# Narrower waits for weight loads, and an earlier row for both heads of a pair, in a two-layer macaron transformer

### Which function is being tuned?

```python
def _layernorm(x, axis=-1, eps=1e-5):
    m = jnp.mean(x, axis=axis, keepdims=True)
    v = jnp.var(x, axis=axis, keepdims=True)
    return (x - m) / jnp.sqrt(v + eps)
...
# L0_attn: 16 heads of 64
qkv = x @ W_qkv.T
scores = jnp.einsum('bhqd,bhkd->bhqk', q, k) * scale
weights = jax.nn.softmax(scores, axis=-1)
out = jnp.einsum('bhqk,bhkd->bhqd', weights, v)
out = out @ W_o.T + b_o
# L1_attn: linear attention, q, k, v of width 512, running state M
y_t = jnp.einsum('bij,bj->bi', M, q_t)
M = M + v_t[:, :, None] * k_t[:, None, :]
# L1_ffn: 8 gates; cnt weighs experts by how many gates pass 0.3
p = jax.nn.softmax(jnp.einsum('bsd,ed->bse', x, gate_W), axis=-1)
h = jnp.einsum('nd,ehd->neh', x2, expert_W)
final = jnp.einsum('neh,ne->nh', h, scale)
out = jnp.einsum('nh,dh->nd', final, out_W)
...
x = x + 0.5 * L0_ffn(ln(x));  x = x + L0_attn(ln(x));  x = x + 0.5 * L0_ffn(ln(x))
x = x + 0.5 * L1_ffn(ln(x));  x = x + L1_attn(ln(x));  x = x + 0.5 * L1_ffn(ln(x))
```

### What was edited?

The function `emit_ln` now returns, beside its last VectorE count, the count after each normalized chunk, the tag of its second broadcast and the count after the kept statistics. `efence` is a `guard()` taken before the layer norm of a sublayer. Weight loads behind the layer norm wait for `efence` and for the TensorE work emitted so far, in place of a full `guard()`. The buffer of the V weights is allocated ahead of the layer norm, and its first half is loaded there; the V matmuls of the first token tile wait for their own chunk. In the softmax attention, the logarithm rows of both heads are made and written to `rowbuf` before the second pass of the first head. A hook `MM_LINES` that stays None records lines in a build and adds no instruction.

```diff
             return Sdv.c
+            return {"done": (Sdv, Sdv.c), "xln": xtags, "b2": b2,
+                    "keep": keep_dv}
...  attn_l0
+                efence = guard()
                 xln = asb("axln", [128, DC * T], BF16)
-                emit_ln(xln)
+                wv_bf = asb("awv", [128, DC * 512], BF16)
+                chv = wchain()
+                def load_wv(vh, w0):
...
+                wv_tags = [load_wv(0, efence + [(Spe, Spe.c)]), None]
+                lnr = emit_ln(xln)
...
                         for vh in range(2):
-                            ch = wchain()
-                            for dc in range(DC):
-                                wv_tag = dma(
...
-                                    wait=(guard() if dc == 0 else ()))
+                            if vh == 1:
+                                wv_tags[1] = load_wv(1, [(Spe, Spe.c)])
+                            wv_tag = wv_tags[vh]
...
-                                            if ti == 0 and vh == 0:
-                                                wmm += guard()
+                                        if ti == 0 and vh == 0:
+                                            wmm = list(wmm) + \
+                                                [lnr["xln"][dc]]
...  attn_l0, second pass of a pair
+                            bslot = []
+                            for hh in range(2):
+                                dcol = d2t[:, 32 + hh * 16:48 + hh * 16]
+                                tsc("vector", dcol, ...)
+                                act(dcol, dcol, AF.Ln, ...)
+                                tsc("vector", dcol, dcol, -64.0, ...)
+                                with nc.psum_tensor(uid("abp"), ...) as bps:
+                                    transpose(bps[0:16, 0:128], dcol, ident_f, ...)
+                                    cp("vector",
+                                       trtmp[0:16, 128 * hh:128 * hh + 128],
+                                       bps[0:16, 0:128],
+                                       wait=[(Spe, Spe.c)] +
+                                            ([rowslot["g1"]] if rowslot["g1"]
+                                             else []), inc=Sdv)
...
+                                g1 = dma(CR, rowbuf.ap()[slot:slot + 1, :] ...)
+                                rowslot["g1"] = g1
+                                bslot.append((slot, g1))
                             for hh in range(2):
...  (K65 and Q65 copies, unchanged)
-                                dcol = d2t[:, 32 + hh * 16:48 + hh * 16]
...  (the same steps, of one head)
-                                rowslot["g1"] = g1
+                                slot, g1 = bslot[hh]
                                 g2 = dma(CDN, Q65[64:65, :],
...  moe_l1
+                efence = guard()
...
-                              wait=[(Sdv, Sdv.c)], inc=Spe)
+                              wait=[(Sdv, lnr["keep"]), lnr["b2"]], inc=Spe)
...  gate weights, expert weights (each of two), output weights
-                                     wait=(guard() if dc == 0 else ()))
+                                     wait=(efence + [(Spe, Spe.c)]
+                                           if dc == 0 else ()))
...  (the expert weights wait for gsum_dv too, the gate's own VectorE use)
...  attn_l1
+                efence = guard()
...  q, k, k and v weights
-                                     wait=(guard() if dc == 0 else ()))
+                                     wait=(efence + [(Spe, Spe.c)]
+                                           if dc == 0 else ()))
...  output weights: efence + [(Spe, Spe.c), (Sdv, Sdv.c)]
```

More of the change, by code:

```diff
@@ L30 @@
 BUILD_UPTO = 6
+MM_LINES = None
 DBG = None
@@ L196, in mm @@
                tile_position=None):
+            if MM_LINES is not None:
+                import sys
+                MM_LINES.append(sys._getframe(1).f_lineno)
             em.emit("tensor",
@@ L495, in emit_ln @@
                 mr_tok = tok_b[:, 16:32]
+                keep_dv = Sdv.c
                 tsc("vector", m_tok, sum_v, 1.0 / D, None, ALU.mult, inc=Sdv)
@@ L507, in emit_ln @@
                     cp("vector", keep[:, 16:32], m_tok, inc=Sdv)
+                    keep_dv = Sdv.c
                 bcast_tok(r_tok, NT, r_bc[:, :])
                 b2 = bcast_tok(mr_tok, NT, mr_bc[:, :])
+                xtags = []
                 for dc in range(DC):
@@ L517, in emit_ln @@
                        mr_bc[:, :], ALU.subtract, inc=Sdv)
-            return Sdv.c
+                    xtags.append((Sdv, Sdv.c))
+            return {"done": (Sdv, Sdv.c), "xln": xtags, "b2": b2,
+                    "keep": keep_dv}
         def ffn_l0(pre=None, drain=None):
@@ L772, in attn_l0 @@
                     nc.sbuf_tensor(uid(n), s, d))
+                efence = guard()
                 xln = asb("axln", [128, DC * T], BF16)
-                emit_ln(xln)
+                wv_bf = asb("awv", [128, DC * 512], BF16)
+                chv = wchain()
+                def load_wv(vh, w0):
+                    t = None
+                    for dc in range(DC):
+                        t = dma(chv, wv_bf[:, dc * 512:(dc + 1) * 512],
+                                wqkvT.ap()[dc * 128:(dc + 1) * 128,
+                                           2 * D + vh * 512:
+                                           2 * D + (vh + 1) * 512],
+                                wait=(w0 if dc == 0 else ()))
+                    return t
+                wv_tags = [load_wv(0, efence + [(Spe, Spe.c)]), None]
+                lnr = emit_ln(xln)
                 V_tok = asb("avtok", [128, NT * NH * 65], BF16)
@@ L781, in attn_l0 @@
                            1.0, inc=Sdv)
-                    with ExitStack() as vctx:
-                        wv_bf = vctx.enter_context(
-                            nc.sbuf_tensor(uid("awv"), [128, DC * 512], BF16))
+                    if True:
                         for vh in range(2):
-                            ch = wchain()
-                            for dc in range(DC):
-                                wv_tag = dma(
[L789 to L792, removed]
-                                    wait=(guard() if dc == 0 else ()))
+                            if vh == 1:
+                                wv_tags[1] = load_wv(1, [(Spe, Spe.c)])
+                            wv_tag = wv_tags[vh]
+                            wvo = 0
                             with nc.psum_tensor(uid("avps"), [128, 1024],
@@ L808, in attn_l0 @@
                                                dc * T + (ti + 1) * 128],
-                                           wv_bf[:, dc * 512:(dc + 1) * 512],
+                                           wv_bf[:, wvo + dc * 512:
+                                                 wvo + (dc + 1) * 512],
                                            start=(dc == 0),
@@ L943, in attn_l0 @@
                             pv_by = {0: Sdv.c, 1: Sdv.c}
+                            bslot = []
+                            for hh in range(2):
+                                dcol = d2t[:, 32 + hh * 16:48 + hh * 16]
+                                tsc("vector", dcol,
+                                    d2t[:, hh * 16:hh * 16 + 16],
+                                    1e-30, 1e30, ALU.max, ALU.min, inc=Sdv)
+                                act(dcol, dcol, AF.Ln, wait=[(Sdv, Sdv.c)],
+                                    inc=Ssc)
+                                tsc("vector", dcol, dcol, -64.0, None,
+                                    ALU.mult, wait=[(Ssc, Ssc.c)], inc=Sdv)
+                                with nc.psum_tensor(uid("abp"), [16, 512],
+                                                    F32) as bps:
+                                    transpose(bps[0:16, 0:128], dcol, ident_f,
+                                              wait=[(Sdv, Sdv.c)], inc=Spe)
+                                    cp("vector",
[4 more added lines that the diff above has]
+                                             else []), inc=Sdv)
+                                slot = rowslot["i"] % NROW
+                                rowslot["i"] += 1
+                                old = rowslot["tags"][slot]
+                                g1 = dma(CR, rowbuf.ap()[slot:slot + 1, :]
+                                         .rearrange("q (p m) -> q p m", p=16),
+                                         trtmp[0:16,
+                                               128 * hh:128 * hh + 128],
+                                         wait=[(Sdv, Sdv.c), old])
+                                rowslot["g1"] = g1
+                                bslot.append((slot, g1))
                             for hh in range(2):
@@ L1118, in moe_l1 @@
                 mrow = msb("mrow", [1, T], F32)
-                emit_ln(xln, keep=rm_keep)
+                lnr = emit_ln(xln, keep=rm_keep)
                 hsum = msb("mh", [128, DC * T], BF16)
@@ L1159, in moe_l1 @@
```

(16 more changed lines are left out.)

### What did one profiled run look like?

One profiled execution on the slowest core, in us unless ns is written; L12 is line 12 of the kernel. 1 busy time (PEld: TensorE's weight loads), 2 busy tenths in 40 slices (PEclk: granted clock), 3 DMA queues, 4 the chain that ended last, 5 costly groups with the idle time before them and its releaser, 6 DMA issues.

```text
span 6938.7 us, 54174 instructions; the slowest of 8 cores (6877.7 to 6938.7 us)
## 1 busy us (share of the span) xinstructions
PE 3258.1 (47%) x13238; PEld 1271.2 (18%) x13238; DVE 2715.4 (39%) x4227; ACT 1666.6 (24%) x2416; POOL 492.1 (7%) x828
## 2 busy tenths in 40 slices
PE   1003365455355555555555442465555265344345
PEld 0001122222112112111211120222221022122022
DVE  3256755555312122122122226555555322334312
ACT  3301111211034654654664500121121000000100
POOL 1332210010000000000000000000000000000000
PEclk7555587787667667666666775787788577666667
DMA  4433222122100000000000010122121111100022
GB/s 140 134 103 96 87 85 73 43 85 67 21 10 7 8 5 10 5 5 10 5 5 7 7 25 31 57 71 73 56 72 55 29 20 25 15 10 7 13 37 61
DMA packets 142956, 290.62 MB, mean 42 GB/s; under 512 B 35106, under 2 KB 42306, under 8 KB 138050
## 3 DMA queue, kind: packets, MB, share of 16 engines
q0 software_dynamic: 129088, 240.38, 13.4%
q1 hardware_dynamic: 13572, 46.77, 2.1%
HBM read 229.01 MB, written 17.25 MB: 35 GB/s over the span
## 4 chain that ended last, share of the span: by engine, by line
PE 25%; DVE 24%; ACT 21%; DMA 19%; issue 9%; ACTq 1%; DVEq 1%; POOLq 0%; SPq 0%; POOL 0%
ACT aE L243 14%; PE Ops L199 4%; PE meps L199 4%; DVE yconv L219 3%; DVE t1tmp L219 3%; DVE aden L237 3%; PE Hps L199 3%; DMA slg<-wq2s 3%; ACT atmp L243 3%; PE aqkps L199 2%; PE mops L199 2%; ACT ysilu L243 2%; DMA w1sl<-w1h 2%; DVE am2p L232 2%; DVE s2bc L232 2%
## 5 line engine op out<-in xcount | busy, mean ns | idle before, releaser
L199 PE MATMUL Hps<-xsc,slg 128*128 128x512 bf16 (+1 forms) x3584 | 695.9, 346 | 742.0 <-ACT ysilu L243 427.5
L243 ACT ACTIVATE aE<-aA 128x1024 bf16<-128x1024 f32 x512 | 524.3, 1024 | 406.1 <-PE aA L199 304.7
L243 ACT ACTIVATE aE<-asps 128x1024 bf16<-128x1024 f32 x512 | 524.4, 1024 | 249.3 <-PE asps L199 191.7
L199 PE MATMUL Ops<-xsc,slg 128*128 128x512 bf16 x2048 | 482.0, 389 | 150.7 <-DVE xsc L205 101.4
L243 ACT ACTIVATE atmp<-Hps,cbsb,cwsb 128x512 f32<-128x512 f32 x256 | 199.0, 777 | 1455.0 <-DVE hlsv L227 1399.0
L199 PE MATMUL aA<-aKp,aQp 64*128 64x512 bf16 x1024 | 389.6, 580 | 283.6 <-ACT aE L243 254.4
L199 PEld LDWEIGHTS Hps<-xsc,slg 128*128 128x128 bf16 x3584 | 291.3, 110 | 1148.2 <-issue 1019.8
L243 ACT ACTIVATE ln_scr<-x_sb 128x2048 bf16<-128x2048 f32 x48 | 91.7, 1910 | 1294.9 <-DVE x_sb L205 743.6
L199 PE MATMUL asps<-aQ,aK 65*128 65x512 bf16 x1024 | 337.8, 417 | 108.5 <-DMA aQ<-rowbuf 108.5
L219 DVE SCALAR_TENSOR_TENSOR t1tmp<-Hps,cwsb,atmp 128x511 f32<-128x511 f32 (+1 forms) x512 | 247.8, 484 | 350.7 <-ACT atmp L243 323.7
L199 PE MATMUL apps<-aE,avtok 128*65 128x512 bf16 x1024 | 328.3, 404 | 88.3 <-ACT aE L243 48.5
(11 more groups left out here) (183 smaller groups left out, 3855.7 us busy)
## 6 DMA issues: line engine op xcount, KB each, us to landing
slg<-wq1s POOLq DMA_DIRECT2D x128, 512.0 KB, 3.7
slg<-wq2s POOLq DMA_DIRECT2D x128, 512.0 KB, 3.7
w1sl<-w1h POOLq DMA_DIRECT2D x128, 256.0 KB, 3.0
w2sl<-w2h POOLq DMA_DIRECT2D x128, 256.0 KB, 3.1
x_sb<-x SPq DMA_DIRECT2D x8, 1024.0 KB, 5.0
out<-x_sb SPq DMA_DIRECT2D x8, 1024.0 KB, 3.9
ln_rbc<-rowbuf SPq DMA_DIRECT2D x6, 1024.0 KB
ln_mrbc<-rowbuf SPq DMA_DIRECT2D x6, 1024.0 KB
```

The source lines that it names most:

```text
L199: tp=tile_position: e.matmul(o, l, r, start=a, stop=b, tile_position=tp),
L243: s=scale, a=accum: e.activation(o, i, f, bias=b, scale=s, accum_out=a),
```

### How long did it take before?

| | before |
|---|---|
| time, median of 2 runs | 6932.72 us (6918.85 to 6946.59) |
| profiled execution: its time, span of its slowest core (core 5) | 6940.44 us, 6938.7 us |
| PE busy / DVE busy / ACT busy | 3258.1 / 2715.4 / 1666.6 us |
| mean granted TensorE clock, cores 0 to 7 | 0.697 to 0.708 |
| chain that ended last: PE / DVE / ACT / DMA / issue | 25% / 24% / 21% / 19% / 9% |
| softmax attention, first V matmul to last output matmul | 1865.33 to 4091.92 us |

### What happened to the run time?

New time over old: 0.9848, so faster.

The changed kernel takes 6820.72 us (median of 11 runs, 6783.81 to 6870.43) where the kernel before, on the same chip, took 6920.83 us (median of 10, 6894.72 to 6954.5). The ratio is 0.9848, with a 95% interval of 0.9812 to 0.9885: some 100 us less, 1.5%.

The account below looks back on a forecast made before the run. No engine is short of time where the change acts; TensorE waits for late-starting transfers. V 33, linear attention 31, experts 26, head pairs 32 and 8, reloads 5 sum to 135 us: 6798 us, range 6765 to 6840.

Parts of the forecast that it names:

- 5 us on each of eight pairs: Softmax attention head pairs: new order hides the second head's row transfer, 4 us each, 32; first head's copies perhaps 8.
- the load that runs beside the norm: Linear attention: the weight load now runs beside the norm instead of delaying the first matmul to 5963.1; 31 us go.
- all reloads of the kernel: Weight reloads across the kernel: they no longer wait for the last eviction, some 5 us in all.
- the V weights' 33 us: Softmax attention: V weights loaded during the layer norm, first token tile done beside it; some 33 us go.
- the first token tile done beside it: V matmuls of softmax attention: the first token tile done beside the layer norm, within the 33 us for V.
- The experts' 26 us: Two expert sublayers: first weight piece waits only for the second scale's transpose, not both broadcasts; 13 us each, 26.
- The lower clock: TensorE, with fewer pauses, granted a tenth lower clock: costs about 190 us, giving 6990 us; chance of slower 0.03.

### Why was the prediction nearly right, and which term of it failed?

**The main cause of the gain** is the pair order in the softmax attention. The second head's logarithm row no longer goes to DRAM and back behind the K and Q copies, and that took the head pairs from 2045.3 to 2001.5 us (medians of eight cores), nearly half of the measured 100 us. With that part put alone into the kernel before, the same stretch took 1997.6 to 2007.2 us on the eight cores, below every core of the kernel before (2040.7 to 2054.0), at the same granted clock of 0.67 or 0.68. The prediction put 5 us on each of eight pairs, from one pair's transfers. It was 5.5: in the first pair of core 5, the time from the reciprocal that ends the first head to that of the second fell from 74.4 to 70.0 us, of which 3.9 lie between the first head's reciprocal and the second head's first score (17.9 and 13.9 us), and from the last sum of exponentials to the first score at the first head from 7.5 to 6.3.

**The second part is the linear attention**, 29 us in the median of the changed kernel and 36.4 on its slowest core. The prediction said 31 for the load that runs beside the norm, and 5 for all reloads of the kernel. The first was too much: from the norm's first broadcast to the first q matmul the changed kernel took 52.7 us instead of 79.6, 27 less. The sum had left out the 0.1 us between the norm's sixteen operations (1.6 in all) and the 1.7 us from their end to the first matmul, and the broadcasts now take longer beside the load: on core 5 6.3 and 5.6 us where they took 4.9 and 4.8, and 1.0 us more in the median from the first of them to the norm's first operation. The second was too little: on core 5 the k load used to be issued at 5995.7 us, 2.1 behind the last q matmul, and is now issued at 5909.6, 0.5 behind it, and this sublayer's three reloads alone gave 5.2 us in the medians. With these waits alone exchanged in the kernel before, the sublayer's median fell from 570.8 to 533.6 us, of which some 4 us lie in matmuls at a higher granted clock.

**The step that failed is the V weights' 33 us**, the largest term but the pairs': the weights loaded during the layer norm, and the first token tile done beside it. It brought 0.7. The prediction read that the load is emitted ahead of the norm and waits only for earlier work, and took the two to run side by side. It did not say what the norm waits for. `emit_ln` takes its own full guard when it is called, a guard counts every transfer that any queue has been given up to then, and the V load had just been given to one of them. So VectorE and ScalarE stood still until the weights had landed: 29.2 us, with the V load as releaser. Norm and V together took 245.2 us, as good as the 245.9 before. With the norm put behind the guard taken ahead of the load, and nothing else changed, they took 211.5 us, so the 33 us were there to be had and one wait cost them. With the V load moved alone in the kernel before, they took 241.8 us. The first token tile did not run beside the norm either, as the prediction had it. The view of the tile `avps` in the changed kernel, of what its engine sat idle until (us, times), shows a second wait of that kind:

```profile
  DVE avtok L260: 52.9, 1
```

That is the memset of V's column of ones, which VectorE does behind the norm and which the first V matmul counts among the VectorE work ahead of it. It cost little: some 2 us by an estimate, the sixteenth part of the 34.14 us that V's sixteen token tiles of this half took.

**The experts' 26 us were 8 us in the medians, 18 on core 5.** The load starts 13 us earlier, as forecast, but its first pieces run beside the two broadcasts and take up to 6.1 us on core 5 instead of 3.9, so the first expert matmul starts 9.5 us earlier (174.8 us behind the norm's first broadcast in place of 184.3; 175.7 in place of 185.9 in the second sublayer). The Trainium skill (Trainium Kernel Development and Optimization, Key Constraints) says that DMAs issued from different engines run on the same DMA engines and interleave; the trace agrees, with pieces of 5.4 and 6.1 us on one queue while another carries the broadcasts. What came behind the first matmul depended on the granted clock: from its first expert matmul to the next norm's first broadcast the changed kernel's first expert sublayer took 312.5 us on core 2 and 299.5 on core 6, in these windows (us, busy times by engine, then mean granted clock, DMA share, GB/s):

```profile
5506.00:5818.00 312.00, 210.43 (x850) 89.09 (x864) 96.20 (x147) 16.78 (x10) 8.45 (x16) 0.79 0.09 14
...
5499.00:5798.00 299.00, 199.43 (x866) 86.23 (x866) 96.18 (x147) 16.79 (x10) 8.57 (x17) 0.83 0.10 15
```

With the experts' waits alone in the kernel before, the first sublayer took 470 to 473 us on all cores, at a granted clock of 0.83 to 0.85 behind the first expert matmul, where the four cores of the kernel before at 0.84 or 0.85 took 481 to 485. That is some 12 us of the 13 forecast. In the second sublayer the changed kernel's four cores at 0.81 took 454.4 to 455.9 us, and the six of the kernel before at 0.80 or 0.81 took 463.8 to 471.0: again some 12. So the term was nearly right, and the clock hid most of it.

**The lower clock** that the prediction gave as the way to a slower end did not come over the whole run. The cores' mean granted clock was 0.699 to 0.707 in the changed kernel's profiled execution and 0.697 to 0.708 before. It explains differences of 13 us between cores in one sublayer, not the 33 us that are missing.

So the 135 us forecast less the 33 us of V leave 102, and about 100 were measured. The table's medians add up to 81 only (44 for the pairs, 29 for the linear attention, 8 for the experts, 1 for V), because more cores of the changed kernel's profiled execution than of the other's ran the experts at a lower clock (six against four in the first sublayer, four against two in the second). By an estimate with the experts at like clock (23) and the linear attention by its waits alone (26.9 and 5.2) it is 100: 44, 32, 23 and 1. The terms that were too large and those that were too small nearly cancelled, and that is luck, as it is that 6820.72 us fell into the range of 6765 to 6840 with a term of 33 us gone: the range reached 42 us above the forecast, and the kernel before took 6920.83 us in ten runs, 12 less than in the two from which the forecast started. With the norm put behind the earlier guard as well, the ratio was 0.9771 (0.9706 to 0.9836), and this interval holds the 0.981 that the forecast came to.

### What carries over to other kernels?

When a load is moved ahead of other work, read what that work waits for and not only what the load waits for: a blanket wait that counts all queues turns an early load into a late start, and the overlap is lost without any instruction looking wrong. Take the fence before the load is emitted and give it to the work that is to run beside it. A gap that has vanished in the trace counts as a gain only when the whole stretch, from the last unchanged event ahead of it to the first one behind it, has become shorter.

### What did the runs show of the hardware?

Broadcasts and weight loads that ran at the same time took longer: on core 5 the 256 KB pieces of an expert's weight went from 3.9 to 5.4 and 6.1 us, and a 1 MB broadcast from 4.9 to 6.3 us. The broadcasts alone scatter too (two of the kernel before, with no load beside them, took 5.8 and 5.9 us); in the median of eight cores, the two of the linear attention took 1.0 us longer beside the load, 12.7 for 11.7 from the first's start to the norm's first operation. An expert's load started 13 us earlier was worth 9.5 us.

Cores of one execution of the changed kernel differ by 13 us in a stretch of 300 us with the same instructions (312.5 us on core 2, 299.5 on core 6), at a mean granted clock of 0.79 and 0.83. Not all of it is spent at 0.5 (1.2 GHz) or 1.0 (2.4 GHz): from 5715 to 5750 us the granted clock of core 2 was 0.81, and the trace has 133 matmuls of 128x512 there; from 5702 to 5737 us, in the same run of output matmuls, core 6 was granted 1.0 and did 164. Why one was held at 0.81 is open. A part of the change that is worth 10 us shows in a stretch that ends ahead of the long matmul run, and is lost in the whole sublayer's time.
